# A new order of the instruction streams in the sixteen-head attention stages

## The diff under test

Only the order of calls in the turn loops of TensorE, ScalarE and VectorE is another; GpSimd's list and all functions stay. ScalarE and VectorE now take the denominators and the division of sequence k-1 at the end of turn k, where they took those of k-2 at the beginning of the next one. On TensorE `turn_maxima(k, 1)` and `pv(k-1, 7)` come ahead of the end of the turn, and scores run one step further ahead. On VectorE `inner_moments` and `inner_normed` come one after the other in one turn, the latter behind `add_output`, and `take_values` stands last.

```diff
 # TensorE
                     for k in range(-3, count + 2):
-                        turn_maxima(k - 1, 1)
-                        pv(k - 2, 7)
+                        scores(k, 2)
                         values(k)
-                        scores(k, 1)
                         turned_scores(k - 1, 1)
                         turn_normed(k + 1)
-                        scores(k, 2)
+                        scores(k, 3)
                         project(k + 1, 0)
                         turned_scores(k - 1, 2)
-                        scores(k, 3)
                         pv(k - 1, 0)
+                        scores(k, 4)
+                        turned_scores(k - 1, 3)
                         project(k + 1, 1)
-                        turned_scores(k - 1, 3)
                         pv(k - 1, 1)
-                        scores(k, 4)
+                        scores(k, 5)
                         turned_scores(k - 1, 4)
                         project(k + 1, 2)
-                        scores(k, 5)
                         scores(k, 6)
                         pv(k - 1, 2)
+                        turned_scores(k - 1, 5)
                         project(k + 1, 3)
-                        turned_scores(k - 1, 5)
+                        pv(k - 1, 3)
                         scores(k, 7)
-                        pv(k - 1, 3)
                         turned_scores(k - 1, 6)
+                        pv(k - 1, 4)
                         output(k - 2)
-                        pv(k - 1, 4)
+                        turned_scores(k - 1, 7)
+                        pv(k - 1, 5)
+                        turn_maxima(k, 0)
+                        pv(k - 1, 6)
                         scores(k + 1, 0)
-                        turned_scores(k - 1, 7)
-                        turn_maxima(k, 0)
-                        pv(k - 1, 5)
-                        pv(k - 1, 6)
+                        scores(k + 1, 1)
+                        pv(k - 1, 7)
+                        turn_maxima(k, 1)
                         turned_scores(k, 0)
 # ScalarE
                     for k in range(-3, count + 2):
-                        denominators(k - 2)
+                        weights(k - 1, 0)
                         take_normed(k + 1)
                         weights(k - 1, 1)
                         high(k + 1, 0)
                         weights(k - 1, 2)
+                        weights(k - 1, 3)
                         high(k + 1, 1)
-                        weights(k - 1, 3)
                         weights(k - 1, 4)
                         high(k + 1, 2)
                         high(k + 1, 3)
                         weights(k - 1, 5)
                         weights(k - 1, 6)
                         weights(k - 1, 7)
-                        weights(k, 0)
+                        denominators(k - 1)
 # VectorE
                     for k in range(-3, count + 2):
-                        inner_normed(k + 1)
-                        take_values(k)
                         outer_normed(k + 2)
-                        maxima(k, 1)
-                        normalise(k - 2)
+                        maxima(k, 2)
                         split(k + 1, 0)
-                        maxima(k, 2)
-                        split(k + 1, 1)
                         maxima(k, 3)
                         maxima(k, 4)
+                        split(k + 1, 1)
+                        maxima(k, 5)
+                        inner_moments(k + 2)
                         split(k + 1, 2)
-                        maxima(k, 5)
                         maxima(k, 6)
                         split(k + 1, 3)
                         maxima(k, 7)
+                        negate(k)
                         add_output(k - 2)
-                        negate(k)
-                        inner_moments(k + 2)
+                        inner_normed(k + 2)
                         outer_moments(k + 3)
                         add_maxima(k, 0)
                         maxima(k + 1, 0)
+                        maxima(k + 1, 1)
                         add_maxima(k, 1)
+                        normalise(k - 1)
+                        take_values(k + 1)
```

## What the kernel has to compute

```python
h = layernorm(x, ln1_scale, ln1_shift)
q = (h @ wq).reshape(b, t, 16, 8)      # k, v likewise
scores = jnp.einsum('bqhd,bkhd->bhqk', q, k)
scores = jnp.where(mask, -jnp.inf, scores)            # causal
attn = jax.nn.softmax(scores / np.sqrt(8), axis=-1)
ctx = jnp.einsum('bhqk,bkhd->bqhd', attn, v).reshape(b, t, 128)
x = x + ctx @ wo + bo                  # then a mixture of experts
```

## Where the time went without the edit

| | |
|---|---|
| median of 3 runs | 2130.24 us (2129.65 to 2131.69) |
| profiled execution | 2133.86 us, its span 2132.1 us |
| mean granted clock of TensorE | 0.85 |
| TensorE (PE) busy | 1792.4 us, 84% |
| VectorE (DVE) busy | 1454.8 us, 68% |
| ScalarE (ACT) busy | 1032.4 us, 48% |
| GpSimd (POOL) busy | 484.6 us, 23% |

### Profiler output for the unedited kernel

The page is one execution under the profiler, slowest core; times in us unless marked ns, Lnnn a source line. Parts: engine busy times, 40 slices in busy tenths (PEclk is TensorE's granted clock), DMA queues, the critical chain, the costliest instruction groups (busy, mean ns, idle before and its releaser), DMA issues. The chain is left out here.

```text
span 2132.1 us, 32254 instructions
## 1 busy us (share of the span) xinstructions
PE 1792.4 (84%) x11744; PEld 1267.9 (59%) x11744; DVE 1454.8 (68%) x3033; ACT 1032.4 (48%) x1587; POOL 484.6 (23%) x560
## 2 busy tenths in 40 slices
PE   5799986799987675699979977877788859997999
PEld 4688875588863343366568843443444425664888
DVE  4455554455547897677556659999999956774665
ACT  3344423344423320154434448989999832544453
POOL 1122221222215641233323310000000012333332
PEclk9799998899987887599989977769776556998999
DMA  4000000000010000000000000000000000000000
GB/s 183 1 1 1 1 1 0 1 1 1 1 60 0 0 1 0 0 2 2 2 1 1 1 1 1 1 1 1 1 1 1 1 0 1 2 2 1 6 6 11
DMA packets 5098, 15.97 MB, mean 7 GB/s; under 512 B 208, under 2 KB 4304, under 8 KB 4432
## 3 DMA queue, kind: packets, MB, share of 16 engines
q1 hardware_dynamic: 4944, 13.91, 1.7%
HBM read 12.86 MB, written 1.05 MB: 7 GB/s over the span
## 5 line engine op out<-in xcount | busy, mean ns | idle before, releaser
L936 DVE TENSOR_TENSOR SCR<-SCR,PS 128x512 f32<-128x512 f32 x320 | 219.3, 686 | 309.3 <-ACT SCR L866 303.0
L866 ACT ACTIVATE SCR<-PS 128x512 f32<-128x512 f32 x320 | 190.6, 596 | 427.9 <-PE PS L798 417.7
L809 PEld LDWEIGHTS PS<-W,SCR 128*128 128x128 f32 (+1 forms) x2560 | 335.4, 192 | 27.8
L809 PE MATMUL PS<-W,SCR 128*128 128x128 f32 (+1 forms) x2560 | 337.2, 275 | 0.0
L1009 POOL TENSOR_TENSOR ROWS<-W,ROWS 128x704 fp32r<-128x704 f32 (+1 forms) x128 | 194.2, 1517 | 504.2 <-ACT ROWS L837 504.2
L796 PE MATMUL PS<-ROWS 128*128 128x512 f32 (+1 forms) x640 | 282.1, 441 | 6.7 <-DVE SCR L936 6.5
L798 PE MATMUL PS<-ROWS 128*128 128x512 f32 (+1 forms) x640 | 255.5, 399 | 0.0
L797 PE MATMUL PS<-ROWS 128*128 128x512 f32 (+1 forms) x640 | 255.1, 399 | 0.0
L479 POOL TENSOR_TENSOR rstd<-var,minus_half 128x2 f32<-128x2 f32 x96 | 65.7, 702 | 783.2 <-DVE var L462 783.0
L491 PE MATMUL PS<-SCR 128*32 128x256 f32 (+1 forms) x3072 | 188.3, 374 | 5.5 <-DVE YALL L1836 4.9
L1223 ACT ACTIVATE SCR<-PS 128x768 f32<-128x768 f32 x128 | 103.6, 810 | 94.0 <-PE PS L1125 94.0
(11 more groups left out here) (263 smaller groups left out, 3206.1 us busy)
## 6 DMA issues: line engine op xcount, KB each, us to landing
W<-in_w SPq DMA_DIRECT2D x1, 4418.0 KB, 16.0
W<-in_w SPq DMA_DIRECT2D x1, 3072.0 KB, 10.4
W<-in_w SPq DMA_DIRECT2D x1, 2106.0 KB, 19.5
W<-in_w SPq DMA_DIRECT2D x1, 1484.0 KB, 22.6
XALL<-in_x SPq DMA_DIRECT2D x4, 256.0 KB, 5.6
out<-XALL SPq DMA_DIRECT2D x4, 256.0 KB, 2.3
W<-in_w SPq DMA_DIRECT2D x1, 456.0 KB, 4.0
```

Of the source, the lines that this page charges most:

```text
L809: last = mm(bank(5 + ge % 2, t * D, t * D + D), m_hid[0:m, g % 3, t * P:t * P + P], w(pre + "_down", u * D, D, rows=m), start=(g % nch == ...
L866: A(m_sg[0:m, g % 3, :], PS[0:m, 1 + g % 2, :], ACT.Silu).then_inc(m_silu, 1)
L936: TT(m_hid[0:m, g % 3, :], m_sg[0:m, g % 3, :], PS[0:m, 3 + g % 2, :], ALU.mult).then_inc(m_h, 1)
```

## On the chip

Slower: a run takes 1.4% more time than it did.

The kernel became slower: 2161.18 us (median of 4 executions, 2152.49 to 2163.53) against 2129.94 us (2124.9 to 2131.69), a ratio of 1.0141 with a 95% interval of 1.0119 to 1.0163. The profiled executions differ by 28.0 us of span, 2160.1 against 2132.1.

A forecast was written before the change was run, and what follows sets the result against it. TensorE was taken as the limit, busy 21.74 of 22 us at clock 1.00. Lost overlap 5 plus VectorE's stand 6, less 1 for the ramp, gave 2140 us, range 2130 to 2150.

The forecast's parts named there:

- The limit: Steady turns of the sixteen-head stages: TensorE busy 21.74 of 22 us, so at most 0.3 us a turn, about 4 us, winnable.
- The lost overlap: TensorE, each turn: parting turned_scores(2) and scores(3), which overlapped back to back, costs about 0.35 us, 5 us in all.
- The waits that cancel: Division ahead of take_values, one turned step before turn_normed: about 0.3 us more wait each turn, cancelled by waits closed elsewhere.
- VectorE's stand in the even turns: VectorE waits about 3 us at inner_normed for GpSimd's deviation; TensorE's slack leaves 1.3 us, four to six turns: 5 to 8 us.
- a stand of TensorE costs its own length: Steady turns, clock 1.00: with no operation added or removed, a new order can only close or open waits of TensorE.
- Less 1 for the ramp, where the slow clock hides waits: While the clock is still slow in the ramp, waits are hidden, taking 1 off the summed loss.
- The strongest way to the other side: TensorE's spare work hides VectorE's stand, overlap is worth nothing, earlier project and turned steps close gaps: 2125 us; faster given 0.13.

## Review

### Why the prediction was wrong

**What was forecast and what came.** The direction was right: slower. I forecast 2140 us, range 2130 to 2150, and it took 2161.18. The main cause of the measured outcome is TensorE's clock. In the new order VectorE stands 2.37 us in each even turn for a deviation that GpSimd makes; TensorE then stands 0.67 and 0.22 us, and behind that its clock fell to half in the middle of the steady stage. The clock also rose late in the fill (the first turns of a stage, before the first output product). Where nothing else was changed than GpSimd's deviation (taken up behind the causal cut of step 4, not 7), the even turns went from 28.20 and 25.30 us to 22.69 at clock 1.00, and the kernel from 2161.18 to 2149.27 us.

**The limit.** "TensorE is the limit, busy 21.74 of 22 us at clock 1.00, and no more than 4 us can be won": nothing here speaks against it. No kernel had a full turn shorter than the old 22.14 us by more than 0.02 us. But "a new order can only close or open waits of TensorE", which stood beside it, leaves out the clock, and that is where the prediction failed.

**The lost overlap, forecast at 0.35 us a turn and 5 us in all.** Right in kind. Overlaps worth 0.64 us are lost and 0.14 won in an odd turn, 0.50 net; the full turns grew by 0.55 us, and there are eight of them, 4.4 us. That the sum came near is luck: I had too small a loss in a turn and too many turns, about fourteen.

**The waits that cancel.** 0.3 us a turn newly opened between the values and the next transposes, and as much closed elsewhere: right. TensorE waits 0.27 us there and 0.17 us for the last exponentials, in place of 0.39 us in the old turn, so 0.05 net.

**VectorE's stand in the even turns, forecast at 3 us for VectorE and 1.3 us for TensorE, 5 to 8 us in all.** Right in kind, somewhat less in size. VectorE stood 2.37 us for GpSimd's deviation. The values came 1.07 us and the transposes 1.03 us later in the turn than in the kernel with the early deviation (8.04 and 9.35 us against 6.97 and 8.32 us behind the output product). Four such turns make 4.1 us.

**The step that failed: that a stand of TensorE costs its own length.** I had the clock at 1.00 in every steady turn, as the old trace showed it, and asked only how long TensorE would wait. The even turns lost 5.51 and 2.61 us in each stage over the odd ones, and only 1.03 us of each is the stand; 2 x (4.48 + 1.58) = 12.1 us is the slow clock behind it. The trace shows the clock at 1.00 with TensorE busy 2.11 of 3 us, and then at 0.50 for about 10 us in which TensorE has no gap. The same was seen with one moved call in the old order: with VectorE's inner_normed alone put behind inner_moments the kernel took 2159.85 us. There a stand of 2.09 us cost 2.2 us where the clock held and about 6 us where it fell. The clock fell in 4 of the 4 even turns with a lengthened stand in the new order, in 4 of 4 when the fill alone was put back into the old order, and in 3 of 4 with the moved call in the old order. It fell in 1 of 4 where inner_moments and inner_normed were put back and a single stand of 0.67 us was left. It fell in none of the 24 full turns of the three kernels with the deviation behind step 4, whose waits stay at 0.27 us or less. What decides whether it falls is open: in the kernel with turns -3 to 1 in the old order it held behind a single stand of 0.85 us in both stages. The Trainium skill, "TensorE: Matmul & The Clock Gate", section "A second HAM failure mode: psum-queue depth-cycling", tells of a kernel in which frequent short idle times of TensorE between groups of matmuls make the clock swing between its two levels. This case agrees, with 0.67 and 0.22 us of idle time ahead of a stretch of 10 us at 0.50.

**"Less 1 for the ramp, where the slow clock hides waits".** Wrong, and the second half of the loss: the first output came 4.08 and 8.85 us later, 12.9 us together. In the fill the clock is at 0.50, where the four matmuls of a projection take 2.07 us in place of 1.13, so work that runs before the clock rises costs nearly twice as much. 1.6 of the 12.9 us are only the later place of the output product in the list. 2.05 us in each stage come ahead of the first turn of maxima: with the deviation early and turns -3 to 0 in the old order they were gone, and the time was 2145.76 us against 2149.27 with the new fill, a difference that the executions' ranges do not keep apart. The rest is that the clock rose later: about 52 and 64 us after the stage's first transposes in the new kernel, 49 and 51 us in the old one. With the deviation early and turns -3 to 0 in the old order it rose after 62 and 51 us. With turn 1 in the old order as well it rose after 49 and 51 us and the kernel took 2137.41 us, 8.4 us less; ten executions of this kernel and four of the other do not overlap. So the order of turn 1 counts for the rise. Chance counts too: with turns -3 to 0 old and the deviation late, the clock rose after 62 us in one stage, and in the other after 22.6 us, to fall again and rise once more at 46.5 us. The Trainium skill, "TensorE: Matmul & The Clock Gate", section "What's actually happening", says that the point of the rise varies from run to run of one kernel, by about half a microsecond. Here it varied by more than 10 us between stages with the same lists. Why the new turn 1 holds the rise back is not settled, as TensorE has fewer gaps in it: between about 40 and 44 us after the first transposes, at clock 0.50 in both, it was busy 3.16 of 4 us with the old turn 1 and 4.00 of 4 with the new one.

**The strongest way to the other side**, that TensorE's spare work hides all of VectorE's stand: it hid 1.3 of 2.37 us, as the values came 1.07 us late. It did not take place.

**The sum, as measured.** +12.1 us slow clock in the even turns, +4.1 us stands, +4.4 us base of the turns, +12.9 us fill, -2.1 us drain, -3.5 us in unchanged stages of that execution: 27.9 of the 28.0 us of span. My forecast held the second and third term (11 us forecast, 8.5 measured), and neither of the two that are larger.

### What to carry to other kernels

Where TensorE is busy nearly all of the time, as here with 21.74 of 22 us, price a new wait by what the clock may do behind it and not by its own length: behind stands of 0.67 us and more the slow clock cost up to 4.5 us here. A value that a third engine makes (GpSimd's deviation) must be looked up in that engine's own order: moving its consumer up without its producer made VectorE's whole stand, and moving the producer to an earlier pause of GpSimd, behind which 2.31 us of idle time were still left, took it away at no cost. In the fill, where the clock is at half, compare orders by the moment at which the clock rises, in several traces, as it varies from one to the next, and check the turn in which it rises (turn 1 here) apart from the steady ones: a list that is good for the steady turn may be the wrong one for it.

### What the runs showed of the hardware

- The clock can stay at half for long while TensorE shows no idle time: in the kernel with the early deviation, turns -3 to 0 old and turn 1 new, it was at 0.50 from 900 to 916 us with TensorE busy 4.00 of every 4.00 us.
- In the kernel with the early deviation and turns -3 to 1 in the old order, the clock stayed at 1.00 behind a stand of 0.85 us in both stages; in the new order it fell to 0.50 behind stands of 0.67 and 0.22 us.
- With one moved call in the old order, the same stand of 2.09 us, at the same place of two even turns of one execution, was followed by the clock at 0.50 in one (28.33 us) and by nothing in the other (24.34 us).
- Matmuls on different row groups that follow each other directly overlap: turned_scores(2) and scores(3) together took 0.76 us in the old kernel, where a turned_scores and a scores step that each stand beside a weighing take 0.37 and 0.75 us. turned_scores(5) and scores(7), on the same row groups, saved only 0.14 us.
